# A four-sequence transformer layer: two TensorE tile modes, float32 q and k products, maxima rows by DMA, and one scan of two sums

**Profiler page.** The page is one execution under the profiler, slowest core; times in us unless marked ns, Lnnn a source line. Parts: engine busy times, 40 slices in busy tenths (PEclk is TensorE's granted clock), DMA queues, the critical chain, the costliest instruction groups (busy, mean ns, idle before and its releaser), DMA issues. The chain is left out here.

```text
span 1007.0 us, 15560 instructions
## 1 busy us (share of the span) xinstructions
PE 899.1 (89%) x5528; PEld 552.0 (55%) x5528; DVE 569.4 (57%) x858; ACT 467.9 (46%) x740; POOL 669.4 (66%) x397
## 2 busy tenths in 40 slices
PE   0689998999999989999999899999999994526996
PEld 0445554566556545565565446655655554426996
DVE  3666677554655675457557754565566313643664
ACT  1345565544444655445446554454445432414664
POOL 3548887776966877768657577676577760572675
PEclk9899999999999999999999899999999996557999
DMA  4200111000011110000000000000000004342331
GB/s 159 67 1 12 30 40 32 12 12 12 11 28 28 27 32 12 11 11 12 13 12 11 11 11 12 12 12 11 13 12 22 12 12 152 128 142 75 91 90 37
DMA packets 39413, 36.23 MB, mean 36 GB/s; under 512 B 22827, under 2 KB 30375, under 8 KB 39344
## 3 DMA queue, kind: packets, MB, share of 16 engines
q1 hardware_dynamic: 34512, 22.69, 8.4%
q0 software_dynamic: 4832, 12.63, 4.0%
HBM read 27.00 MB, written 8.10 MB: 35 GB/s over the span
## 5 line engine op out<-in xcount | busy, mean ns | idle before, releaser
L443 POOL TENSOR_TENSOR psum_keys<-psum_keys,probs 128x1024 f32<-128x1024 f32 x192 | 467.5, 2435 | 223.3 <-ACT probs L469 208.0
L535 DVE TENSOR_REDUCE mx<-max_scores 128x2 f32<-128x1024 f32 x252 | 308.2, 1223 | 246.1 <-PE max_scores L661 245.5
L469 ACT ACTIVATE probs<-scores 128x1024 f32<-128x1024 f32 x256 | 250.4, 1025 | 245.0 <-PE scores L645 245.0
L674 PE MATMUL values<-probs,v 128*64 128x512 f32 x1024 | 250.2, 610 | 0.0
L661 PE MATMUL max_scores<-k_hi,q_hi 64*128 64x512 f32 x504 | 116.1, 457 | 18.1 <-DVE mx L535 17.3
L674 PEld LDWEIGHTS values<-probs,v 128*64 128x64 f32 x1024 | 62.5, 137 | 107.7 <-issue 83.3
L661 PEld LDWEIGHTS max_scores<-k_hi,q_hi 64*128 64x128 f32 x504 | 47.8, 186 | 118.6 <-issue 85.6
L639 PE MATMUL scores<-q_hi,k_hi 64*128 64x512 f32 x512 | 102.0, 394 | 0.0
L645 PE MATMUL scores<-max_rows,ones_rows 64*128 64x512 f32 x512 | 101.9, 393 | 0.0
L643 PE MATMUL scores<-q_hi,k_lo 64*128 64x512 f32 x512 | 101.8, 393 | 0.0
L641 PE MATMUL scores<-q_lo,k_hi 64*128 64x512 f32 x512 | 101.6, 392 | 0.0
(11 more groups left out here) (162 smaller groups left out, 1108.1 us busy)
## 6 DMA issues: line engine op xcount, KB each, us to landing
den<-den_inverse_rows SPq DMA_DIRECT2D x64, 128.0 KB, 3.0
xs<-sorted_rows SPq DMA_DIRECT2D x39, 129.0 KB, 2.1
expert_weights<-experts SPq DMA_DIRECT2D x8, 578.0 KB, 7.8
sorted_rows<-pad_row_s SPq DMA_DIRECT2D x9, 129.0 KB, 3.1
den_by_query<-den SPq DMA_DIRECT2D x64, 2.0 KB, 2.0
den_inverse_rows<-den_by_query SPq DMA_DIRECT2D x64, 2.0 KB, 1.5
out<-row_out,row_id POOLq DMA_INDIRECT x39, 2.6
probs<-wqk SPq DMA_DIRECT2D x1, 512.0 KB, 3.7
```

Source lines behind the costliest of these rows:

```text
L443: nc.gpsimd.tensor_tensor(ps[half][:], ps[half][:], pr[:, g % RING, :], ALU.add).then_inc(key_sums, 1)
L469: nc.scalar.activation(pr[:, g % RING, :], s_ps[g % 2][:], ACT.Exp, scale=SCALE).then_inc(exp_done, 1)
L535: nc.vector.tensor_reduce(mx2[:, t, :, kt], max_tile(STEPS * u + 2 * t + kt), AX.X, ALU.max).then_inc(red_done, 1)
L674: last = nc.tensor.matmul(o_ps[r, :], vb[p][:, kt, r], pr[:, g % RING, cols(a)], start=(kt == 0), stop=(kt == TPB - 1))
```

**Starting point.**

- time, median of 3: 1010.06 us (1008.48 to 1011.36)
- the profiled execution: 1008.71 us, span 1007.0 us
- PE busy: 899.1 us, 89%
- POOL busy: 669.4 us, 66%
- DVE busy: 569.4 us, 57%
- ACT busy: 467.9 us, 46%
- granted TensorE clock: 0.946 of full speed

**Computes.**

```python
h = conv_of_one_hot(x, conv_w)                    # x: 4 x 1024 ids, DIM 128
z = layernorm(h)
q, k, v, t = split(z @ W_qkv, 4)                  # 8 heads of 64
out1 = softmax(q @ k.T * 64 ** -0.5) @ v
attn2 = exp(-abs(i - j) / e);  attn2 /= attn2.sum(-1)
out2 = attn2 @ t
h = h + concat([out1, out2]) @ W_out + b_out      # per head
z = layernorm(h)
probs = softmax(z @ Ws + bs)                      # 8 experts, the best one taken
h = h + (gelu(z @ W1[e] + b1[e]) @ W2[e] + b2[e]) * probs.max(-1)
```

**Modification.**

- The q and k products: one plain float32 product in two column tiles of 64, in place of three float32r products in the full array. The split copies of the input and the weights (`x_hi`, `x_lo`, `w_hilo`) go.
- The v, `tp` (second attention) and `out` (projection) products: each full-array matmul becomes two with 64 columns of stationary data.
- The rows of negated maxima: a DMA turns the 128x4 tile into a row of 512; the transposes on TensorE and the copies on ScalarE go. For that the queries of a maxima tile are every fourth one.
- The scan from the right runs over the result of the scan from the left and gives both sums at once, so `tp` has one product per token tile, not two. The factor goes into `m2`.
- `o_out` gets a second buffer. SyncE's DMAs follow a timetable as well; the fourth score product alone waits for the row.

```diff
-            pe.append((first + 0.35 * (g % 2), ("qk", u, s)))
+            for i in range(PASSES):
+                pe.append((first + 0.35 * (g % 2) + 0.08 * i, ("qk", u, s, i)))
...
-            early = 1.1 if u + half == 0 else 0
-            dve.append((s0 + x - 1 + 0.05, ("neg", u, half)))
-            pe.append((s0 + x + 0.9 - early, ("row", u, half)))
-            act.append((s0 + x + 1.2 - early, ("row", u, half)))
+            dve.append((s0 + x - 0.95, ("neg", u, half)))
+            sp.append((s0 + x - 0.9, ("row", u, half)))
...
+                    if kind == "row":
+                        sp.wait_ge(neg_set, n + 1)
+                        if n == 0:
+                            sp.wait_ge(init, 4)
+                        if u > 0:
+                            sp.wait_ge(s_full, STEPS * (u - 1) + TPB * (part + 1))
+                        for a, r in enumerate(heads):
+                            sp.dma_start(mr[part][r.start:r.start + 1, :].bitcast(F32), nm[:, a, :].bitcast(F32)).then_inc(row_in, 16)
...
-                nc.scalar.activation(m2[:], o_ps[:, 0:DIM], ACT.Copy).then_inc(m2_ready, 1)
+                nc.scalar.activation(m2[:], o_ps[:, 0:DIM], ACT.Copy, scale=1 - DECAY ** 2).then_inc(m2_ready, 1)
...
-                        nc.scalar.activation(xh[:, cols(part)], place(e), ACT.Copy).then_inc(xh_done, 1)
...
-                        nc.scalar.activation(mr[part][:], bank[:], ACT.Copy).then_inc(copied, 1)
...
-                nc.vector.tensor_copy(whl[:, :, 0, :], wqk_s).then_inc(w_hi, 1)
-                dve.wait_ge(w_hi, 1)
-                nc.vector.tensor_tensor(whl[:, :, 1, :], wqk_s, whl[:, :, 0, :].bitcast(F32), ALU.subtract).then_inc(w_hi, 1)
...
+                            dve.wait_ge(row_in, 32 * n)
+                        nc.vector.tensor_reduce(nm[:].rearrange("p a t -> p t a"), mx2[:, tiles, :, :], AX.X, ALU.max, negate=True).then_inc(neg_set, 1)
...
-                        nc.vector.tensor_tensor(xl[:, cols(part)], place(e), xh[:, cols(part)].bitcast(F32), ALU.subtract).then_inc(xl_done, 1)
...
-                    elif kind == "bwd":
-                        first = part * HALF
-                        if not part:
-                            dve.wait_ge(scanned, SCANNED["bwd", u, 1])
-                        nc.vector.tensor_tensor_scan(bwd[:, cols(part)][:, ::-1], xs[:, first + 1:first + HALF + 1][:, ::-1], rate[:],
-                                                     0.0 if part else bwd[:, HALF:HALF + 1], ALU.add, ALU.mult).then_inc(scanned, 1)
+                    elif kind == "both":
+                        if part:
+                            dve.wait_ge(scanned, SCANNED["fwd", u, 1])
+                            nc.vector.tensor_scalar(start[:], fwd[:, SEQ - 1:SEQ], DECAY / (1 - DECAY ** 2), None, ALU.mult).then_inc(start_set, 1)
+                            dve.wait_ge(start_set, u + 1)
+                            if u > 0:
+                                dve.wait_ge(misc_full, MISC_FULL["tp", u - 1, 1])
+                        else:
+                            dve.wait_ge(scanned, SCANNED["both", u, 1])
+                        nc.vector.tensor_tensor_scan(both[:, cols(part)][:, ::-1], rate[:], fwd[:, cols(part)][:, ::-1],
+                                                     start[:] if part else both[:, HALF:HALF + 1], ALU.mult, ALU.add).then_inc(scanned, 1)
...
+                        if kt == 0 and i == PASSES - 1:
+                            pe.wait_ge(row_in, 32 * (2 * u + half + 1))
...
-                            last = nc.tensor.matmul(max_tile(n)[:, a, :], qh[p][r, t * P:(t + 1) * P], kh[p][r, cols(kt)], start=True, stop=True)
+                            queries = qh[p][r, cols(t // QUAD)][:, t % QUAD::QUAD]
+                            last = nc.tensor.matmul(max_tile(n)[:, a, :], queries, kh[p][r, cols(kt)], start=True, stop=True)
...
-                        w = whl[:, 2 * (u % PAIRS) + (kind == "k")]
-                        nc.tensor.matmul(place(e), w[:, 0, :], xh[:, cols(part)], start=True, stop=False)
-                        nc.tensor.matmul(place(e), w[:, 1, :], xh[:, cols(part)], start=False, stop=False)
-                        nc.tensor.matmul(place(e), w[:, 0, :], xl[:, cols(part)], start=False, stop=True).then_inc(misc_full, 1)
+                        pe.wait_ge(xf_done, 2 * (u // PAIRS) + part + 1)
+                        w = wqk_s[:, 2 * (u % PAIRS) + (kind == "k"), :]
+                        for a, r in enumerate(heads):
+                            last = nc.tensor.matmul(place(e)[r, :], w[:, r], xf[:, cols(part)], start=True, stop=True)
...
-                            last = nc.tensor.matmul(bank[:, t * P:(t + 1) * P], xf[:, kt * P:(kt + 1) * P], wv_s[:, off:off + 2 * DHEAD],
-                                                    start=True, stop=True)
-                        last.then_inc(misc_full, 1)
-                    elif kind == "row":
-                        wait_bank(e)
-                        pe.wait_ge(neg_set, 2 * u + part + 1)
-                        for t in range(TPB // 2):
-                            last = nc.tensor.transpose(bank[:, t * P:(t + 1) * P], nm[:, t, :], c.ident[:])
+                            for r in heads:
+                                last = nc.tensor.matmul(bank[r, t * P:(t + 1) * P], xf[:, kt * P:(kt + 1) * P][:, r], wv_s[:, off:off + 2 * DHEAD],
+                                                        start=True, stop=True)
...
-                            nc.tensor.matmul(bank[:, t * P:(t + 1) * P], fwd[:, token::TPB], m2[:], start=True, stop=False)
-                            last = nc.tensor.matmul(bank[:, t * P:(t + 1) * P], bwd[:, token::TPB], m2[:], start=False, stop=True)
+                            for r in heads:
+                                last = nc.tensor.matmul(bank[r, t * P:(t + 1) * P], both[:, token::TPB][:, r], m2[:], start=True, stop=True)
...
-                                last = nc.tensor.matmul(place(e)[:, t * DIM:(t + 1) * DIM], ov[:, (PAIRS * u + k) % (2 * PAIRS), tile * P:(tile + 1) * P],
-                                                        wo1[:, k, :], start=(k == 0), stop=(k == PAIRS - 1))
+                                tokens = ov[:, (PAIRS * u + k) % (2 * PAIRS), tile * P:(tile + 1) * P]
+                                for r in heads:
+                                    last = nc.tensor.matmul(place(e)[r, t * DIM:(t + 1) * DIM], tokens[:, r], wo1[:, k, :],
+                                                            start=(k == 0), stop=(k == PAIRS - 1))
```

More of the change, by code:

```diff
@@ L56 @@
 CHUNK = HALF // P
+PASSES = 4
 STAGE = STEPS * PAIRS
@@ L61, in timetable @@
 def timetable():
-    pe, act, dve, pool = [], [], [], []
+    pe, act, dve, pool, sp = [], [], [], [], []
     for u in range(NPAIR):
@@ L100, in timetable @@
             act.append((s0 + x + 2 + 1.8, ("den", u, half)))
+            sp.append((s0 + x + 4.2, ("den", u, half)))
             dve.append((s0 + x + 5.7, ("rcp", u, half)))
+            sp.append((s0 + x + 5.9, ("inv", u, half)))
             pool.append((s0 + x + 8.6, ("norm", u, half)))
@@ L106, in timetable @@
             pool.append((before - STAGE + 16.7 + 8 * i, ("gather", b, i)))
+        sp.append((before - STAGE + 30, ("edges", b)))
         for half in range(2):
@@ L116, in timetable @@
         pool.append((before + 56.7, ("xs", b)))
[L117 to L122, removed]
+        for x, half in ((45.6, 0), (46.9, 1)):
+            pe.append((before + x, ("xt", b, half)))
+            act.append((before + x + 0.3, ("xt", b, half)))
+        for x, kind, half in ((7.3, "fwd", 0), (13.8, "fwd", 1), (29.8, "both", 1), (43.3, "both", 0)):
             dve.append((here + x, (kind, b, half)))
-        for x, half in ((55.6, 0), (63.6, 1)):
+        for x, half in ((54.9, 0), (62.9, 1)):
             pe.append((here + x, ("tp", b, half)))
-            dve.append((here + x + 0.5, ("tp", b, half)))
+            dve.append((here + x + 0.6, ("tp", b, half)))
         late = 12 if b == BATCH - 1 else 0
-        for x, half in ((15.6, 0), (23.6, 1)):
+        for x, half in ((14.9, 0), (22.9, 1)):
             pe.append((after + x + late, ("out", b, half)))
-            dve.append((after + x + late + 0.5, ("out", b, half)))
-    return [[e for _, e in sorted(todo, key=lambda x: x[0])] for todo in (pe, act, dve, pool)]
-PE_ORDER, ACT_ORDER, DVE_ORDER, POOL_ORDER = timetable()
+            dve.append((after + x + late + 0.6, ("out", b, half)))
+    return [[e for _, e in sorted(todo, key=lambda x: x[0])] for todo in (pe, act, dve, pool, sp)]
+PE_ORDER, ACT_ORDER, DVE_ORDER, POOL_ORDER, SP_ORDER = timetable()
 def counted(order, kinds):
     return {e: n + 1 for n, e in enumerate(e for e in order if e[0] in kinds)}
-MISC_FULL = counted(PE_ORDER, ("q", "k", "v", "row", "den", "xt", "tp", "out"))
-COPIED = counted(ACT_ORDER, ("v", "row", "den"))
+MISC_FULL = counted(PE_ORDER, ("q", "k", "v", "den", "xt", "tp", "out"))
```

(132 more changed lines are left out.)

12 lines of the change are left out of this document (3 added, 9 removed).

**Effect.** Faster: a run takes 3.0% less time than it did.

| | before | after |
|---|---|---|
| time, median | 1010.71 us (1008.48 to 1012.71) | 980.03 us (978.63 to 981.09) |
| ratio | | 0.9696 (95% interval 0.9671 to 0.9721) |
| span of the profiled execution | 1007.0 us | 979.0 us |

The changed kernel is 3.0% faster, by 30.7 us. First its busy time in one stretch of the attention phase (the row that answers to the earlier trace rows).

What follows compares the result with a forecast made beforehand. The prediction took TensorE to bound the attention phase, so its queue counts in full. From 1010 us, 46 saved and 28 added gave 992, taken as 989 since ScalarE and VectorE also lose work; range 960 to 1022.

Steps and rivals of the forecast that it cites:

- The transposes: Attention phase, TensorE's queue: removing 32 jobs of transposes for the maxima's rows saves 21 us.
- the DMA would hide: Rows of maxima: the DMA that replaces the transposes has about two steps to land and should hide.
- The tp job: Second attention: half the products but twice the loads of half the width, 4.0 to 1.9 us; 8 jobs give back 17.
- nearly free: q and k jobs: one slow float32 pair replaces three fast products nearly free; one mode switch less saves about 3 us.
- v and out: The v and out products in two column tiles: counted as saving 0 to 5 us.
- The prologue without the splits of weights and input: Start of the kernel: losing the splitting of weights and input saves about 3 us.
- The strided maxima: Maxima's weights read at every fourth float: 150 ns stride cost per load, 128 times 0.22, adds 28 us.
- The second tile, for which I put down half: Second maxima tile, behind scores: shows about half of the 150 ns stride cost; the first shows it whole.
- the feared case: Maxima: a tile's two strided loads run in sequence, 256 times 0.3 or 77 us, ending at 1041; slower had 0.21.
- ScalarE and VectorE would lose work: Other engines: both lose work, the reason given for taking 989 us rather than 992.

**Why the prediction was right, and which of its terms were off.**

**Outcome and main cause.** The forecast was 989 us with a range of 960 to 1022; the measured time is 980.03, against 1010.71 before. TensorE is the bottleneck of the attention phase (busy 148.4 of 150 us after the change, 180 of 180 in a stretch before it), and the change shortened its queue by about 55 us: 24.0 from the tp jobs, 19.2 from the transposes that a DMA replaced, 7.0 from v, 2.6 from q and k and 2.2 from out. The strided read of the maxima's weights cost 15.1 of that again, and new waits about 10. Each product and the transposes were put back by a run, and the cycle with the job in question showed its cost again; the second buffer of `o_out` and the timetable of SyncE had no run. With the transposes back such a cycle took 0.60 us more. With two scans back a tp job took 2.11 us, not 1.02, and the kernel 6.6 us more; with v, tp and out back in the full array tp took 2.11 us as well, and the kernel 11.4 us more.

**The transposes, forecast 21 us.** Right. A cycle of two steps with a row of maxima made by transposes took 4.97 us and one without 4.38, so 0.60 us each and 19.2 in all. The total of the run with the transposes and packed weights, 17.9 us above the same kernel with the DMA, is near that partly by chance: it holds 12.8 us of waits for ScalarE's copy that the order of jobs in that run brought, and 11.0 us less wait for the maxima. That the DMA would hide was right as well: it landed in 2.0 us in the median, and no wait of TensorE names it.

**The tp job, forecast 4.0 to 1.9 us, 17 us in all.** The mechanism was half seen and the size was off: it went from 4.02 us to 1.02, 24.0 us in all. The forecast counted half as many products, and then took twice the number of loads, half as wide, to cost about the same as before. This step failed: column tiles halved the time per product too. One scan in the full array measured 2.11 us, two scans in column tiles also 2.11, and one scan in column tiles 1.02. The job is paced by its strided loads, 336 ns each for 128 columns and 211 for 64. In the full array its 8 loads filled 1.98 us of 2.11, while a v job of the same shape with packed loads took 1.09 us. In the changed kernel 16 loads of half the width fill 1.05 us:

```profile
209.44 1.05 PEld L716 LDWEIGHTS misc<-m,from_both 128*64 128x64 f32 x16 [0.24 <-issue]
```

One by one 16 loads of 211 ns would take 3.4 us, so about three were under way at a time; of the 8 wide ones, 336 ns each in 1.98 us, fewer than two. The Trainium skill, TensorEngine Tiling (Array Packing), section Key Properties, says that different tiles can load weights and multiply in parallel; the halved job agrees, as 16 records of column tiles took 1.08 us where 8 of the full array took 2.10.

**q and k "nearly free" (one plain float32 product for three float32r ones), forecast 3 us.** Right. A job went from 0.90 us to 0.86, 2.6 us in all. With three float32r products put back the kernel was slower by 1.8 us, within the intervals. A pair of plain float32 products in column tiles has the time of three float32r products and a change of mode; no run had the plain product in the full array.

**v and out (two column tiles for the full array), forecast 0 to 5 us.** Too little: 9.2 us. v went from 1.10 us to 0.88, out from 3.77 to 3.49; back in the full array they took 1.09 and 3.77 again.

**The prologue without the splits of weights and input, forecast 3 us.** Wrong: the first maxima tile starts at 37.97 us, before the change at 37.36. Only 1.30 us of the splits was on TensorE's path (a wait for VectorE's `x_lo`), and it is gone. But the three q and k jobs ahead of that tile take 1.74 us each, where three float32r products took about 1.3, and so the gain is used up. And TensorE's start waits for GpSimd, 13.9 us where it was 13.2, behind two more fills of memory.

**The strided maxima, forecast 28 us.** Half of it was right. A load rose from 185 ns to 307, and the first tile behind the values from 0.34 us to 0.46: 15.1 us. The second tile, for which I put down half, showed nothing (0.32 us with either read), because its load runs under the scores. The loads of a first and a second tile in the changed kernel, whose products start at 114.77 and 117.09:

```profile
114.77 0.31 PEld L664 LDWEIGHTS max_scores<-k_hi,q_hi 64*128 64x128 f32 x2 [0.81 <-issue]
...
116.85 0.31 PEld L664 LDWEIGHTS max_scores<-k_hi,q_hi 64*128 64x128 f32 x2
```

The two loads of a tile ran side by side (0.31 us for both), so the feared case, 77 us for loads one after the other, did not occur. With the weights of the maxima read packed the kernel was 11.2 us faster than the changed one, less than 15.1, since the cycles in which TensorE waits for another engine did not shrink with it.

**Not forecast: waits.** A shorter cycle on TensorE meets unchanged work on VectorE and GpSimd. The wait for VectorE's maxima grew from 17.3 us to 23.0, the waits for GpSimd by 4.2. Each run that gave TensorE more work again had a shorter wait for the maxima: 17.5 us with v, tp and out in the full array, 19.3 with two scans. That ScalarE and VectorE would lose work held for ScalarE alone (467.9 to 446.9 us busy); VectorE went from 569.4 to 577.7. One such wait by the timeline of the changed kernel (columns: start, duration, engine, line; in brackets the idle time before it and what ended it):

```profile
215.60 2.95 POOL L439 TENSOR_TENSOR x_scaled<-x,inv_sums_s 128x1024 f32<-128x1024 f32 x1
...
216.22 3.41 DVE L551 TENSOR_TENSOR psum_keys<-probs 128x1024 f32<-128x1024 f32 x1
...
220.15 1.21 DVE L534 TENSOR_REDUCE mx<-max_scores 128x2 f32<-128x1024 f32 x1
...
221.41 0.62 PE L664 MATMUL max_scores<-k_hi,q_hi 64*128 64x512 f32 x2 [1.25 <-DVE mx L534]
```

VectorE's sum, 1.21 us at its fastest, took 3.41: it began while GpSimd's product was under way (to 218.55) and ended 1.08 us after it. The next maxima came late, and TensorE stood for 1.25 us. The Trainium skill, SBUF — State Buffer, section Who interferes with whom, has VectorE and GpSimd share one port pair under an exclusive lock; this timing agrees. The 32 sums took 57.0 us here and 41.2 in the kernel before, where none took over 1.66. In the changed kernel three took 3.40 or 3.41 us and three 3.06 to 3.08, all six begun while a product of GpSimd was under way; after each of the six TensorE stood for 0.89 to 1.25 us, 6.5 us together, which is the size of the growth of 5.7. This is read from the trace; no run moved GpSimd's products away, so it is not shown by experiment.

**The sum.** The forecast was -46 + 28, or 992, taken down to 989 for the other engines; the traces give -55 + 15 + 10, or 980. Gains too small by 9 us and a stride too dear by 13 both put the forecast too high; the missed waits offset 10 of these 22 us. So the nearness of 989 to 980 is partly luck: it is the rest of larger errors of both signs. And the range ended at 1022, though the forecast's own worst case was 1041.

**What to carry to other kernels.**

Where one engine is saturated and runs a fixed cycle, difference whole cycles that differ in one job: here this gave every job within a few hundredths of a microsecond, and each experiment confirmed its job, also where its total was blurred by waits. The slower weight read of the maxima was charged only where the load is exposed, behind a change of tile mode (0.12 us), and not under running products. Where loads fill the job, as in tp, narrower loads in two tiles were worth more than fewer products led to expect. And take off a part of the summed gain for the waits that a shorter cycle opens on the next engine: here 10 of 40 us.

**What the runs showed of the hardware that was not expected.**

- Column tiles of 64 halved a job of strided float32 loads (2.11 to 1.02 us) and shortened one of packed loads by a fifth (v, 1.10 to 0.88 us), with twice the instructions.
- A read at every fourth float takes a weight load of 128 columns from 185 to 307 ns (64 rows, the maxima); at every eighth it is 336, packed 196 (128 rows, tp and v before the change).
- 64 DMAs that spread a 128x4 tile over a row of one partition, 2 KB each, landed in 2.0 us in the median (at most 3.4) beside the phase's other traffic, and no engine's wait names them.
